# A recurrence with a routed expert layer: a routing table every four steps, and the tile's product last in its step

**Trace summary.** The page is one execution under the profiler, slowest core; times in us unless marked ns, Lnnn a source line. Parts: engine busy times, 40 slices in busy tenths (PEclk is TensorE's granted clock), DMA queues, the critical chain, the costliest instruction groups (busy, mean ns, idle before and its releaser), DMA issues.

```text
span 252.7 us, 5968 instructions
## 1 busy us (share of the span) xinstructions
PE 227.8 (90%) x1748; PEld 204.3 (81%) x1748; DVE 170.2 (67%) x721; ACT 111.1 (44%) x396; POOL 139.5 (55%) x168
## 2 busy tenths in 40 slices
PE   7999999999999999999999999999987799999400
PEld 3788889788998999899989998999976699999300
DVE  0557777876866676678766776677777868898400
ACT  2677777645354445353535353534333113233100
POOL 8000743446464656566665747474747666677760
PEclk9999999999999999999999999999999659999855
DMA  6999997779989888969797989248975359997210
GB/s 211 395 378 383 396 347 240 281 203 384 342 243 307 307 297 283 317 240 324 259 286 281 344 287 325 80 180 243 347 233 195 140 169 383 290 299 237 88 57 0
DMA packets 31669, 66.98 MB, mean 265 GB/s; under 512 B 4241, under 2 KB 13077, under 8 KB 31510
## 3 DMA queue, kind: packets, MB, share of 16 engines
q1 hardware_dynamic: 22692, 40.52, 49.3%
q0 software_dynamic: 8528, 25.70, 27.0%
q10 hardware_dynamic: 420, 0.40, 0.6%
HBM read 38.75 MB, written 28.77 MB: 267 GB/s over the span
## 4 chain that ended last, share of the span: by engine, by line
PE 82%; DVE 4%; DMA 3%; issue 3%; ACT 2%; POOL 2%; ACTq 0%; DVEq 0%; POOLq 0%
PE acc L738 47%; PE py L738 17%; PE hTp L785 10%; PE tTp L825 5%; DMA whr<-WhR 2%; ACT rows L451 2%; POOL out L404 2%; PE prk L738 2%; PE hTp L825 2%; DMA out<-tile_out,tile_id 1%; DVE tile_out L690 1%; DVE hl L554 1%; DVE hs_lo L678 1%; DVE scan L628 0%; ACT hh L460 0%
## 5 line engine op out<-in xcount | busy, mean ns | idle before, releaser
L393 POOL DMA_INDIRECT sorted_rows<-rows,slot x64 | 62.8, 981 | 61.2 <-DVE slot L608 45.9
L404 POOL DMA_INDIRECT out<-tile_out,ring x55 | 55.4, 1007 | 38.8 <-DVE tile_out L690 26.2
L554 DVE TENSOR_TENSOR hl<-hTp,hh 128x128 fp32r<-128x128 f32 x128 | 31.3, 286 | 41.6 <-ACT hh L460 41.5
L451 ACT ACTIVATE rows<-acc 128x256 f32<-128x256 f32 x64 | 24.6, 384 | 37.9 <-PE acc L738 37.9
L738 PE MATMUL acc<-whr_hi,hh 128*128 128x264 f32 (+1 forms) x128 | 40.4, 336 | 0.5 <-ACT hh L460 0.5
L738 PE MATMUL acc<-wx_lo,x_hi 128*128 128x256 f32 x124 | 39.9, 322 | 0.0
L460 ACT CAST hh<-hTp 128x128 fp32r<-128x128 f32 x128 | 27.8, 269 | 25.1 <-PE hTp L785 25.1
L490 ACT CAST hs_hi<-tTp 128x256 fp32r<-128x256 f32 x52 | 19.4, 373 | 38.0 <-PE tTp L825 38.0
L738 PE MATMUL acc<-whr_lo,hh 128*128 128x264 f32 (+1 forms) x128 | 34.1, 286 | 0.0
L738 PE MATMUL acc<-wx_hi,x_hi 128*128 128x256 f32 x124 | 31.8, 279 | 0.0
L785 PE MATMUL hTp<-ident,rows 128*128 128x128 f32 x128 | 27.6, 297 | 1.6 <-ACT rows L451 0.8
(11 more groups left out here) (126 smaller groups left out, 516.6 us busy)
## 6 DMA issues: line engine op xcount, KB each, us to landing
ring<-sorted_rows SPq DMA_DIRECT2D x71, 264.0 KB, 4.5
rows<-x SPq DMA_DIRECT2D x16, 512.0 KB, 7.9
xg<-xT SPq DMA_DIRECT2D x15, 512.0 KB, 6.5
sorted_rows<-filler SPq DMA_DIRECT2D x8, 264.0 KB, 9.1
ring<-weT SPq DMA_DIRECT2D x1, 2048.0 KB, 11.6
sorted_rows<-rows,slot POOLq DMA_INDIRECT x64, 6.5
out<-tile_out,ring POOLq DMA_INDIRECT x55
xg<-xT SPq DMA_DIRECT2D x1, 384.0 KB, 5.9
```

The lines of the kernel that those rows point to most:

```text
L393: pool.indirect_dma_start(out=srt[:, :], out_offset=bass.IndirectOffsetOnAxis(ap=slot[:, t:t + 1], axis=0), in_=rows[v][:, s, :], in_offse ...
L404: pool.indirect_dma_start(out=out_rows, out_offset=bass.IndirectOffsetOnAxis(ap=index, axis=0), in_=tile_out[q % RO][:, :], in_offset=None ...
L451: nc.scalar.activation(rows[v][:, s, 0:D], acc[t % NA][:, 0:D], ACT.Tanh).then_inc(h_ready, 1)
L554: V.tensor_tensor(hl[:, k, :], hTp[k][:, 0:P], hh[:, k, :].bitcast(F32), ALU.subtract).then_inc(lo_ready, 1)
```

**Starting point.**

- median of three runs: 253.34 us
- profiled execution, its own time: 254.94 us
- its span: 252.7 us
- granted TensorE clock, mean: 0.952
- TensorE busy: 227.8 us, 90%
- VectorE busy: 170.2 us, 67%
- ScalarE busy: 111.1 us, 44%
- GpSimd busy: 139.5 us, 55%
- chain of waits, TensorE's share: 82%

**Task.**

```python
def step(prev_h, xw_t):                      # 64 steps, batch 128, width 256
    next_h = jnp.tanh(prev_h @ Wh + xw_t)    # xw = x @ Wx + b
...
logits = hs @ router_w.T + router_b          # 8 experts
weights = max(softmax(logits)); top1 = argmax(softmax(logits))
y = (hs @ expert_w[top1].T + expert_b[top1]) * weights
out = x + y                                  # (128, 64, 256) float32
```

**Change tried.** The tuple of rounds goes from nine to fifteen: every group of four steps from step 8 on has its own table. By the program's own arithmetic, tiles stood at steps 22 to 26 and 29 to 94, and stand now at 18, 22 to 69 and 71 to 92. The rounds that end before step 20 get their parts by one rule, and the table's state is advanced (count_on) in the step of its copy, ahead of place, where it stood one step later (but for a few rounds). On TensorE, in a step with a tile, the begin of the projection stands before the table matmul and the high part, and the tile's product stands last, behind the recurrence's low part. In a step without a tile the projection's begin stays where it was.

```diff
-TABLES = (12, 20, 28, 36, 44, 52, 56, 62, 64)
+TABLES = (8, 12, 16, 20, 24, 28, 32, 36, 40, 44, 48, 52, 56, 62, 64)
...
-PART_A = {12: 14, 62: 63, 64: 65}
-PART_B = {12: 15, 62: 63, 64: 65}
-PART_C = {12: 15, 62: 63, 64: 66}
-PART_D = {12: 16, 62: 63, 64: 66}
-COPY = {12: 17, 62: 64, 64: 67}
-COUNT_ON = {12: 18, 52: 56, 62: 64}
+PART_A = {62: 63, 64: 65}
+PART_B = {62: 63, 64: 65}
+PART_C = {62: 63, 64: 66}
+PART_D = {62: 63, 64: 66}
+COPY = {62: 64, 64: 67}
+COUNT_ON = {}
+for _n in TABLES:
+    if _n < SLOW:
+        PART_A[_n], PART_B[_n], PART_C[_n], PART_D[_n], COPY[_n], COUNT_ON[_n] = _n + 2, _n + 3, _n + 3, _n + 3, _n + 4, _n + 4
...
-    COUNT_ON.setdefault(_n, _n + 5)
+    COUNT_ON.setdefault(_n, COPY[_n])
...
+                if t in on and on[t] < FINAL:
+                    count_on(on[t])
                 if t in PLACE:
                     place(PLACE[t])
-                if t in on and on[t] < FINAL:
-                    count_on(on[t])
...
+                busy = TILE_AT.get(t) is not None
+                if busy and t + 3 < T:
+                    project_begin(t + 3)
                 if t in copy:
                     table(copy[t])
...
+                if t < T:
+                    recur_low(t + 1)
+                if t in RANK_LATE:
+                    rank(RANK_LATE[t])
+                if not busy and t + 3 < T:
+                    project_begin(t + 3)
                 q = TILE_AT.get(t)
...
                     product(q, matrix_at[q - FIRST[ROUND_OF[q]]])
-                if t < T:
-                    recur_low(t + 1)
-                if t in RANK_LATE:
-                    rank(RANK_LATE[t])
-                if t + 3 < T:
-                    project_begin(t + 3)
                 if t in RANK:
                     rank(RANK[t])
```

**Effect.** The kernel now needs 3.0% less time.

The kernel with the change takes 245.93 us (median of 4 runs, 245.62 to 247.61) beside 253.56 us of the kernel before (4 runs). The ratio is 0.970 with a 95% interval of 0.964 to 0.976: 3.0% faster, 7.6 us. The profiled execution has a span of 245.7 us and a mean granted clock of 0.946. One execution further down, of 257.86 us, was in a slower state of the chip and is left out of its ratio.

A forecast was written before the change was run, and what follows sets the result against it. The prediction took TensorE in program order as the bound between 20 and 190 us; -5.0 - 1.1 + 1.2 + 1.0 - 3.8 = -7.7 us, against 2 us of VectorE delays, gave 247.5 us, range 243.5 to 252.

The forecast's parts named there:

- The order's gain: In each tile step on TensorE, covering the tanh and the cast of h's high part saves 0.22 us.
- A table: In the recurrence, each round's counts, table matmul and register loads cost about 0.5 us.
- VectorE as a new limit: In the recurrence, VectorE's added table work delays h's low part: 2 us; as the limit, about 258 us in all.
- The early rounds: At the early steps of the recurrence, the new early rounds add 1.2 us.
- the tile of step 18: One of three tiles moved from the tail into the recurrence, which add some 1 us there; about 0.3 us for this one.
- Three tiles fewer in the tail: In the tail, GpSimd issues scatters 1.25 us each, so three fewer tiles there save 3.8 us.

**Why the prediction was right in its total and wrong in its terms.**

Times inside a kernel are read below from the start of a step's tanh on ScalarE, which begins that step's work ("tanh 44" is that of step 44); the tail is what lies behind tanh 63.

**The main cause.** The change is faster because of TensorE's new order in tile steps. With the order alone on the old rounds the kernel took 240.96 us, 14.0 us less than before on the same chip; the whole change brings 7.6 us. The new rounds alone made it 1.1% slower (257.53 us beside 255.0). No kernel with more rounds beat the order alone: its ratio to the kernel before is 0.944, that of the whole change 0.970, and 0.947 and 0.950 for the two repaired versions told below. The total of the prediction, 247.5 us with a range of 243.5 to 252, held the measured 245.93 us, and so did its direction. But of the sum behind it no large term had the right size, and the errors cancelled, so that the total was right by luck as well.

**The order's gain had the right mechanism and was sized too small.** The prediction said that four matmuls were too few to cover the tanh, that the product's seven would do, and that the projection's begin would cover the cast of h's high part, at 0.22 us a tile step. An ordinary tile step went from 3.19 to 2.79 us, 0.40 us. With the projection's begin alone put back behind the low part it was 2.96 us (and the kernel took 250.59 us, a ratio of 0.986), so the product's place is worth 0.23 us and the begin's 0.17 us. Over steps 30 to 62 the prediction booked 5 us, tables included; from tanh 30 to tanh 62 the kernel went from 105.3 to 94.0 us, 11.3 us. The prediction counted the 0.21 us at the tanh alone that the trace showed as idle and put no figure on the cast. The traces show two prices per wait: at the cast the wait itself costs 0.05 us and the matmul behind it starts its successor 0.23 us later instead of 0.12 (123.53, 123.81 and 124.04 us before). The Trainium skill, TensorE: Matmul & The Clock Gate, Architectural detail: the array is 16× 32×32, not 1× 128×128, says that TensorE's queue pulls weight loads ahead of matmuls in flight. The trace agrees: in the flow a load starts 0.12 us ahead of its matmul (124.90 for the matmul at 125.02), behind the cast both start at 123.81. TensorE's weight loads, before and then after:

```profile
123.81 0.19 PEld L738 LDWEIGHTS acc<-whr_hi,hh 128*128 128x128 f32 x1
...
124.90 0.19 PEld L741 LDWEIGHTS acc<-whr_hi,hh 128*128 128x128 f32 x1
```

That the exposed load is the second price is argued from this; the 0.11 us are measured.

**A table was priced too high.** The prediction took 0.5 us for each round, so that a second one in eight steps would take back about 0.3 of the 0.9 us that four steps gain from the order. Eight steps with two tables took 23.59 us in the kernel after (tanh 44 to tanh 52, 129.04 to 152.63), eight with one table 23.42 us in the kernel with the new order alone: 0.17 us for a second table. Under the old order the second one could not be seen (26.13 us with the new rounds alone, 26.20 us before). The prediction had read the surplus of eight steps over eight ordinary ones as the table's. Under the new order that surplus is 1.1 us with one table (23.42 beside 8 x 2.79) and 1.3 us with two, so most of it is not the second table's; it was not taken apart further.

**VectorE as a new limit did not come.** The prediction set 2 us aside for late low parts. VectorE's own idle time before the 128 operations that make the low part fell from 41.5 to 11.7 us, so the room was used, yet TensorE never waited for one. What did come is the other side of VectorE's load: TensorE waited four times for a table's columns, 4.3 us in all, three of them in early steps, where it waited once, 1.2 us, before.

**The early rounds cost more.** The prediction had 1.2 us for all of them and about 0.3 us for the tile of step 18. From tanh 8 to tanh 21 the kernel went from 29.5 to 33.4 us, 4.0 us. Without the rounds that end at steps 8, 16 and 24 they took 29.9 us, and the kernel 242.19 us, a ratio of 0.947 to the kernel before where the whole change has 0.970. Three steps hold most of it, each with a wait of TensorE for a table's columns (1.24, 1.23 and 0.66 us): tanh 12 to 13 took 3.74 us instead of 2.17, tanh 16 to 17 3.73 instead of 2.96, tanh 20 to 21 3.16 instead of 2.16. In these early rounds the last three of the four parts in which VectorE makes a table lie in one step, and TensorE asks for the columns at the start of the next. The round of step 12 is held so too: its last part and its table stand one step later in the kernel before, where TensorE did not wait for it, and one step earlier in the kernel without the three early rounds, where it waited 1.25 us. That the parts' places are the cause was not tested by itself.

**Three tiles fewer in the tail brought nothing.** This is the step that failed outright: 3.8 us were booked because GpSimd issues its result scatters some 1.25 us apart. It does (1.29 us), and the three missing results are worth 3.9 us of its time. But the prediction took for granted that GpSimd would stay busy. The tail took 60.7 us with 31 tiles before and 61.2 us with 28 after; with the early rounds taken out again it had 31 tiles and 61.0 us. GpSimd issued the last row block 11.1 us behind tanh 63 before and 12.7 us behind it after; from there to the last result it had 38.7 us of results to issue and 2.5 us idle before, 34.8 us of results and 5.4 us idle after. So the 3.9 us went into 2.9 us more idle time and 1.6 us of a later start. The idle time comes from a chain: the last row block is scattered, lands, and only then are the tiles of the last two rounds loaded, 22 of them. The chain that ended last in the kernel after shows it:

```profile
195.99 0.96 POOL sorted_rows L396
...
197.25 3.74 DMA sorted_rows<-rows,slot
...
201.19 0.33 SPq L319
...
201.71 3.38 DMA ring<-sorted_rows
...
205.13 0.61 PE hTp L828 x2
```

With three tiles fewer there is nothing else to do meanwhile: GpSimd stood idle for 4.72 us before the first result of these 22 tiles, at 210.35 us. Six of those 22 tiles need no row of steps 62 and 63. When their loads no longer waited for these rows, the tail fell to 57.0 us and the kernel to 241.58 us, a ratio of 0.950 instead of 0.970. The same easing on the kernel before gave a ratio of 0.9985 (0.9951 to 1.0018) and a tail of 60.9 us. So the three tiles' gain was there to be had (57.0 us beside 60.9, 1.3 us a tile, the price that the prediction had), and was lost to a wait that their absence uncovered and to the later last row block.

**What stays open.** The new rounds with the old order had a tail of 58.5 us, 2.6 us shorter than the whole change with the same 28 tiles (58.51 and 61.15). Of this, 1.6 us are the last row block: GpSimd issued it 11.1 us behind tanh 63 there (208.13 after 196.99) and 12.7 us behind it in the kernel after (197.25 after 184.55). All five kernels with the product in last place have it 12.3 to 12.8 us behind; that the faster recurrence leaves GpSimd less room (eight scatters of 1.27 us or more in each four steps of 11.8 us) was argued, not tested. Another 1.1 us are the hole, 3.65 us there and 4.72 us in the kernel after. In it TensorE's granted clock stayed at 1.00 with the old order (216 to 220 us) and was 0.50 in the kernel after (206 to 208 us); what decides this was not tested either.

**What to carry to other kernels.**

Where an engine runs in program order and its busy row is full, look at the distance between starts of like instructions: a place where it is longer than elsewhere, and where the weight load no longer starts ahead of its matmul, is a wait, and the slow start behind it belongs to its price. Put the longest work that does not depend on a result directly behind the instruction that releases it, and fill the next wait with the next longest; that needs no new work and here the two moves together were worth over 5%. Before counting work moved out of a tail as gained, ask what that work was covering: if a chain of transfers runs beside it, the gain is that chain's slack and no more, until the chain's first wait is cut to what it needs.

**What the runs showed of the hardware.**

- Behind a wait on TensorE the first matmul held the next one back 0.22 or 0.23 us where 0.12 us is the rule, step after step in each kernel in which the cast is not covered (124.04 after 123.81 before; 129.18 after 128.95 with the begin put back), at the full granted clock of 1.00.
- GpSimd's scatters of 128 rows, back to back, started 1.27 us (rows) and 1.29 us (results) apart in the median: mostly 0.96 to 1.00 us busy and 0.30 us between. From 220 to 230 us this was 1.29 us with the DMA engines' busy share at 0.93 (before) and at 0.62 (after) alike. It was near its limit in the recurrence already: 14 in 20 us.
- From 190 to 210 us the granted clock was 0.66 in the kernel after, 0.74 before and 0.86 with the wait eased. In the kernel after it was 0.50, the lower of the two levels, 1.2 GHz, from 192 to 200 us, after TensorE had stood idle 1.18 us for a table's columns (until 189.10); 1.00 from 202 to 204 us; and 0.50 again from 206 to 208 us, after it had stood idle 1.18 and 0.74 us for the tiles' loads. There matmuls started 0.21 us apart instead of 0.12 (205.76, 205.97 us). The kernel before had one such stretch (0.50 from 198 to 208 us), and with the wait eased the second one did not come (1.00 from 196 to 210 us).
